# Chunk phase of a state-space layer reordered: the first chunk ahead of the second swap, results in four banks evicted in pairs, constant products between the chunks

**Profile.** How to read it: one execution, slowest core, us unless ns; L and a number is a source line. 1 busy time by engine, 2 the same in 40 slices (tenths; PEclk the granted TensorE clock), 3 DMA queues, 4 the chain that set the end, 5 groups by cost and what they waited for, 6 DMA issues and landing times. The chain is left out here.

```text
span 217.5 us, 4100 instructions; the slowest of 8 cores (216.7 to 217.5 us)
## 1 busy us (share of the span) xinstructions
PE 183.5 (84%) x1451; PEld 155.7 (72%) x1451; DVE 130.8 (60%) x401; ACT 143.0 (66%) x355; POOL 146.2 (67%) x127
## 2 busy tenths in 40 slices
PE   0097009657999999999999899999989999999995
PEld 0042004656898888998898898989967788888894
DVE  3999978457467396017346677677576263881611
ACT  6998993999759762628578878958958806750000
POOL 4000999899990999991917997997997984651000
PEclk9999655955699999999999999999999999999999
DMA  5970500000485005650099960640494005000202
GB/s 103 319 270 2 187 6 0 3 0 2 139 247 199 0 2 193 194 194 0 3 270 310 318 264 3 214 178 0 157 279 152 3 0 193 2 3 0 80 19 96
DMA packets 4628, 25.02 MB, mean 115 GB/s; under 512 B 640, under 2 KB 1024, under 8 KB 2048
## 3 DMA queue, kind: packets, MB, share of 16 engines
q1 hardware_dynamic: 4608, 24.76, 35.0%
HBM read 23.71 MB, written 1.05 MB: 114 GB/s over the span
## 5 line engine op out<-in xcount | busy, mean ns | idle before, releaser
L179 POOL TENSOR_TENSOR w_low<-w_raw,w_high 128x512 fp32r<-128x512 f32 x72 | 94.0, 1343 | 22.5 <-ACT w_high L164 22.5
L164 ACT CAST w_high<-w_raw 128x2048 fp32r<-128x2048 f32 x20 | 37.9, 1903 | 0.1
L373 POOL TENSOR_TENSOR s_w<-s_g,s_e 128x512 f32<-128x512 f32 x16 | 21.7, 1383 | 19.3 <-DVE s_g L501 18.3
L946 PE MATMUL banks<-x_high,w_low 128*128 128x256 f32 x128 | 33.0, 295 | 0.0
L946 PE MATMUL banks<-x_high,w_high 128*128 128x256 f32 x128 | 31.5, 282 | 0.0
L1159 ACT ACTIVATE at_scores<-at_scores,at_minima 128x128 f32<-128x128 f32 x64 | 24.8, 391 | 6.2 <-DVE at_minima L1262 6.2
L946 PEld LDWEIGHTS banks<-x_high,w_low 128*128 128x128 f32 x128 | 24.4, 190 | 1.4 <-issue 1.2
L946 PEld LDWEIGHTS banks<-x_high,w_high 128*128 128x128 f32 x128 | 24.4, 191 | 0.1
L710 PEld LDWEIGHTS banks<-s_w,s_v 128*64 128x64 f32 x256 | 15.4, 210 | 7.2 <-issue 7.0
L710 PE MATMUL banks<-s_w,s_v 128*64 128x64 f32 x256 | 16.3, 297 | 4.9 <-ACT h L603 4.9
L946 PE MATMUL banks<-x_low,w_high 128*128 128x256 f32 x128 | 17.9, 283 | 0.0
(11 more groups left out here) (206 smaller groups left out, 432.3 us busy)
## 6 DMA issues: line engine op xcount, KB each, us to landing
w_raw<-weights SPq DMA_DIRECT2D x20, 1024.0 KB, 7.9
out<-ff_result SPq DMA_DIRECT2D x3, 256.0 KB, 2.4
ff_lora_a_gate<-la_gate SPq DMA_DIRECT2D x1, 544.0 KB, 8.5
at_out_b<-out_b SPq DMA_DIRECT2D x1, 512.0 KB, 4.5
ff_base_b<-base_b SPq DMA_DIRECT2D x1, 512.0 KB, 5.6
ff_lora_b<-lora_bt SPq DMA_DIRECT2D x1, 512.0 KB, 9.3
s_pack<-pack SPq DMA_DIRECT2D x1, 448.0 KB, 5.3
out<-ff_result SPq DMA_DIRECT2D x2, 128.0 KB, 1.7
```

The source lines that it names most:

```text
L164: nc.scalar.copy(M.high[k][:, :], M.raw[k][:, :]).then_inc(S.w_high, 1)
L179: ins = nc.gpsimd.tensor_tensor(out=M.low[k][:, piece], in0=M.raw[k][:, piece], in1=M.high[k][:, piece].bitcast(F32), op=ALU.subtract)
L373: ins = ptt(out=w[:, r, :, :, :], in0=spread(G[:, :, chunk(k)].rearrange("p c s -> p s c"), 3, NA), in1=spread(E[:, :, chunk(k)].rearrange ...
L946: ins = nc.tensor.matmul(*operands, start=(m == 0), stop=(m == ALL3 - 1))
```

**Old kernel.**

| | before |
|---|---|
| time, median of 3 runs | 219.26 us |
| the profiled execution's own time | 219.23 us |
| its span on the slowest core (core 4) | 217.5 us (all cores 216.7 to 217.5) |
| busy: PE, DVE, ACT, POOL | 183.5, 130.8, 143.0, 146.2 us |
| granted TensorE clock, mean over the span, core 4 | 0.937 |
| granted clock from 31.0 to 36.8 us; from 45.2 to 56.4 us | 0.50; 0.50 |
| one warm-up product with `mean_w`, mean | 936 ns |

**Task.**

```python
def s4d(log_dt, C, B, inv_A_real, A_imag, L):       # H, N = 128, 64; L = 1024
    dt = exp(log_dt)
    Cc, Bc = C[..., 0] + 1j * C[..., 1], B[..., 0] + 1j * B[..., 1]
    A = -exp(inv_A_real) + 1j * A_imag
    dtA = A * dt[:, None]
    Cc = Bc[None] * Cc * (exp(dtA) - 1.0) / A
    V = exp(dtA[:, :, None] * arange(L))
    return 2.0 * einsum('chn,hnl->chl', Cc, V).real

h = s4d(log_dt, x, B, inv_A_real, A_imag, 1024)      # 16 x 128 x 1024
h = h + attention(layernorm(h), w_qkv, b_qkv, w_out, b_out)
h = h + ffn(layernorm(h), gate_w, base_w, base_b, lora_A, lora_B)
```

**Patch.** The second swap moves behind the first chunk's products and its halves of `E` get two banks of their own; the chunks' results go round four banks, and ScalarE evicts them two at a time (the last two singly). The orders of ScalarE and VectorE are written out: roundings come earlier against sines and evictions, one weight cast moves from behind the second swap's copy to ahead of it, another moves down between the last two sines, and a third goes ahead of the last two evictions; the first copy of `E2` comes four decays later. TensorE gets three products with the constant `mean_w` ahead of the first chunk and one ahead of each of the last two, whose results are overwritten. A second way of adding the two parts of `W`, not used before, goes (left out here).

```diff
@@ -38,10 +38,10 @@
 NCH = SEQ // SC
 NM = NB // 2
 NV, NW, NR = 4, 4, 2
-NEAR, FIRST_COPY = 29, 37
-APART = ()
+NEAR, FIRST_COPY = 29, 41
 NQ = 4
 WARM_UP = 5
+IDLE_PRODUCTS = 3
 HS = SEQ // 2
 
 UNIT = 2048
@@ -232,8 +232,12 @@
     whole_e = [V[k][:, :, :].rearrange("p b s -> p (b s)").rearrange("p (a s) -> p a s", a=NA) for k in (1, 3)]
     inv_a, log_dt, aim, br, bi = (inp[:, k, :] for k in range(5))
     both_x = inp[:, 5:5 + 2 * CB, :].rearrange("p (r c) s -> p r c s", r=2)
-    turned_e = banks[:, 0:2, :].rearrange("p q (a s) -> p (q a) s", s=HS)
-    LN_BANK, OUT_BANK = (4, 3), (3, 2)
+
+    def e_banks(h):
+        return banks[:, 2 * h:2 * h + 2, :]
+
+    turned_e = e_banks(1).rearrange("p q (a s) -> p (q a) s", s=HS)
+    LN_BANK, OUT_BANK = (4, 3), (0, 1, 2, 3)
     mean_at, var_at, nwt, rec = ([banks[:, bank, n * P:(n + 1) * P] for bank in LN_BANK] for n in range(4))
 
     in_sem, rest_in, consts, cols = sem("in"), sem("rest_in"), sem("consts"), sem("cols")
...
@@ -290,13 +294,15 @@
 
     def out_at(k):
 
-        return banks[:, OUT_BANK[k % 2], :].rearrange("p (q r x) -> p q r x", q=SC // 2, r=2)
-
-    def leaving(k, odd_s, odd_a, part=0):
-
-        src = out_at(k)[odd_s * NB:(odd_s + 1) * NB, :, part, :].rearrange("p q (c a e) -> p q c a e", c=CB, e=2)[:, :, :, :, odd_a]
-        dst = M.H[odd_a * NB:(odd_a + 1) * NB, :, :, chunk(k)].rearrange("p a c (q e) -> p q c a e", e=2)[:, :, :, :, odd_s]
-        return dst, src
+        return banks[:, OUT_BANK[k % 4], :].rearrange("p (q r x) -> p q r x", q=SC // 2, r=2)
+
+    def leaving(k, n, odd_s, odd_a):
+
+        at = OUT_BANK[k % 4]
+        out = banks[odd_s * NB:(odd_s + 1) * NB, at:at + n, :].rearrange("p k (q r x) -> p (k q) r x", q=SC // 2, r=2)
+        src = out[:, :, 0, :].rearrange("p q (c a e) -> p q c a e", c=CB, e=2)[:, :, :, :, odd_a]
+        tokens = M.H[odd_a * NB:(odd_a + 1) * NB, :, :, k * SC:(k + n) * SC]
+        return tokens.rearrange("p a c (q e) -> p q c a e", e=2)[:, :, :, :, odd_s], src
 
     def half_of(t, h):
 
...
@@ -546,29 +542,38 @@
             dve.wait_ge(x_high, h + 1)
             tt(normed_half(M.XL[:, :, :], h), half_of(M.cen, h), normed_half(M.XH[:, :, :].bitcast(F32), h), ALU.subtract).then_inc(x_low, 1)
 
-        for k in range(3):
-            add_turns(k)
+        add_turns(0)
+        add_turns(1)
         dve.wait_ge(e2_ready, 1)
         turn_e(1, turned_e)
+        add_turns(2)
         after(e_turned)
         frac(1, turned_e)
         wrap(0)
         wrap(1)
         dve.wait_ge(decayed, 1)
         multiply(0)
+        add_turns(3)
         wrap(2)
         decay_e(1)
-        for k in range(NCH - 1):
-            if k + 3 < NCH:
-                add_turns(k + 3)
-            multiply(k + 1)
-            if k + 3 < NCH:
-                wrap(k + 3)
-            if k == NCH - 3:
-                mean_off(0)
+        wrap(3)
+        multiply(1)
+        add_turns(4)
+        multiply(2)
+        wrap(4)
+        add_turns(5)
+        multiply(3)
+        add_turns(6)
+        wrap(5)
+        multiply(4)
+        add_turns(7)
+        multiply(5)
+        wrap(6)
+        wrap(7)
+        mean_off(0)
+        multiply(6)
+        multiply(7)
         scale(0)
-        for k in APART:
-            add_second_part(k)
         dve.wait_ge(filled, NCH)
         low_part(0)
         mean_off(1)
@@ -582,7 +587,7 @@
             act.wait_ge(swapped, h + 1)
             act.wait_ge(e1_ready, h + 1)
             nc.scalar.copy(channels(E2, h).rearrange("p (q a) s -> p q a s", q=2),
-                           banks[:, 0:2, :].rearrange("p q (a s) -> p q a s", s=HS)).then_inc(e2_ready, 1)
+                           e_banks(h).rearrange("p q (a s) -> p q a s", s=HS)).then_inc(e2_ready, 1)
 
         def rounds(k):
             act.wait_ge(summed, k + 1)
@@ -594,14 +599,13 @@
             act.wait_ge(wrapped, k + 1)
             nc.scalar.activation(turns(k), turns(k), ACT.Sin, scale=-TWO_PI).then_inc(sined, 1)
 
-        def leave(k):
-
-
-            act.wait_ge(filled, k + 1)
+        def leave(k, n):
+
+            act.wait_ge(filled, k + n)
             for odd_s in range(2):
                 for odd_a in range(2):
-                    ins = nc.scalar.copy(*leaving(k, odd_s, odd_a))
-            ins.then_inc(freed, 1)
+                    ins = nc.scalar.copy(*leaving(k, n, odd_s, odd_a))
+            ins.then_inc(freed, n)
 
         def square(h):
             act.wait_ge(centred, h + 1)
@@ -638,34 +642,37 @@
             ins = decay(b)
             if b == FIRST_COPY:
                 e_swapped(0)
-            if b == NB - 6:
-                rounds(0)
         ins.then_inc(decayed, 1)
+        rounds(0)
         rounds(1)
         sines(0)
-        rounds(2)
         act.wait_ge(frac_e, 2)
         nc.scalar.activation(turned_e, turned_e, ACT.Sin, scale=-TWO_PI).then_inc(sin_e, 1)
+        rounds(2)
+        rounds(3)
         sines(1)
+        weight_high(nc, act, M, S, 0)
         sines(2)
-        for k in range(NCH - 3):
-            rounds(k + 3)
-            if k == 0:
-                e_swapped(1)
-                weight_high(nc, act, M, S, 0)
-            else:
-                leave(k - 1)
-            if k == 2:
-                weight_high(nc, act, M, S, 1)
-            sines(k + 3)
-        leave(NCH - 4)
+        e_swapped(1)
+        rounds(4)
+        sines(3)
+        sines(4)
+        rounds(5)
+        leave(0, 2)
+        rounds(6)
+        sines(5)
+        leave(2, 2)
+        rounds(7)
+        sines(6)
+        weight_high(nc, act, M, S, 1)
+        sines(7)
         nc.scalar.activation(M.spare[:, :], M.phase[:, 0:1], ACT.Sqrt)
         square(0)
-        leave(NCH - 3)
+        leave(4, 2)
         root(0)
-        leave(NCH - 2)
-        leave(NCH - 1)
         weight_high(nc, act, M, S, 2)
+        leave(6, 1)
+        leave(7, 1)
         weight_high(nc, act, M, S, 3)
         square(1)
         weight_high(nc, act, M, S, 4)
@@ -677,14 +684,13 @@
         pe.wait_ge(consts, 3)
 
         pe.wait_ge(u_ready, 1)
-        for n in range(WARM_UP):
-            nc.tensor.matmul(banks[:, 3, :], M.mean_w[:, :], spread(M.mean_w[:, :], 1, 4), start=True, stop=True)
+        def constant_product(bank):
+            nc.tensor.matmul(banks[:, bank, :], M.mean_w[:, :], spread(M.mean_w[:, :], 1, 4), start=True, stop=True)
+
         def swap_halves(h):
             pe.wait_ge(e1_ready, h + 1)
-            if h:
-                pe.wait_ge(e2_ready, h)
             for q in range(2):
-                ins = nc.tensor.matmul(banks[:, q, :], M.swap[:, :],
+                ins = nc.tensor.matmul(e_banks(h)[:, q, :], M.swap[:, :],
                                        channels(E1, h)[:, q * NA // 2:(q + 1) * NA // 2, :], start=True, stop=True)
             ins.then_inc(swapped, 1)
 
@@ -694,29 +700,51 @@
                                        start=(d == 0), stop=(d == DK - 1))
             ins.then_inc(done, 1)
 
-        swap_halves(0)
-        swap_halves(1)
-        for k in range(NCH):
+        def free_bank(k):
+
+            if k >= 4:
+                pe.wait_ge(freed, k // 2 * 2 - 2)
+
+        def products(k):
             pe.wait_ge(v_ready, k + 1)
             pe.wait_ge(parts, k + 1)
-            if k >= 2:
-                pe.wait_ge(freed, k - 1)
+            if k == 2:
+                pe.wait_ge(e2_ready, 2)
+            free_bank(k)
             for q in range(SC // 2):
 
 
                 for e in range(2):
-                    both = W[k % NW][:, :, 2 * q + e, :, :].rearrange("p r c a -> p r (c a)")
-                    cols_w = both if k in APART else spread(both[:, 0, :], 1, 2)
-                    ins = nc.tensor.matmul(out_at(k)[e * NB:(e + 1) * NB, q, :, :], V[k % NV][:, :, 2 * q + e], cols_w,
+                    both = W[k % NW][:, 0, 2 * q + e, :, :].rearrange("p c a -> p (c a)")
+                    ins = nc.tensor.matmul(out_at(k)[e * NB:(e + 1) * NB, q, :, :], V[k % NV][:, :, 2 * q + e], spread(both, 1, 2),
                                            start=True, stop=True, tile_position=(0, e * NB))
             ins.then_inc(filled, 1)
-            if k == NCH // 2:
-                pe.wait_ge(freed, NCH // 2)
-                pe.wait_ge(summed, NCH)
-                average(M.H, 0, mean_at, averaged)
-            if k == NCH - 3:
-                pe.wait_ge(squared, 1)
-                average(M.sq, 0, var_at, varied)
+
+        for n in range(WARM_UP):
+            constant_product(OUT_BANK[3])
+        swap_halves(0)
+        pe.wait_ge(e2_ready, 1)
+        if IDLE_PRODUCTS:
+            pe.wait_ge(decayed, 1)
+        for n in range(IDLE_PRODUCTS):
+            constant_product(OUT_BANK[0])
+        products(0)
+        swap_halves(1)
+        for k in range(1, 5):
+            products(k)
+        pe.wait_ge(freed, 4)
+        pe.wait_ge(summed, NCH)
+        average(M.H, 0, mean_at, averaged)
+        products(5)
+        pe.wait_ge(squared, 1)
```

(15 more changed lines are left out.)

**After the run.** The edit saved 1.5% of the run time.

The changed kernel takes 216.12 us (median of 4 runs, 215.36 to 216.22) beside 219.27 us of the kernel before: a ratio of 0.985, interval 0.9826 to 0.9873. It is faster by 3.15 us, 1.5%. The profiled execution took 216.22 us.

The account below looks back on a forecast made before the run. TensorE's projections bound the kernel; their start was to move from 64.67 to about 61 us, 3.5 to 4 us earlier, cut to 3.2 us for late evictions or roundings: 216.0 us, 214.3 to 218.2 us in 8 of 10 cases.

Parts of the forecast that it names:

- The bound: TensorE bounds the projections, busy 80 to 120 us; starting them before 64.67 us moves the end almost one for one.
- The fourth eviction and the mean's start: Chunk phase: ScalarE's fourth eviction at about 46 us, the first average on TensorE at 46 to 50 us.
- GpSimd's 1.06 us wait: GpSimd's wait for the first chunk's product goes with that chunk before the second swap; last sum ends near 54.1 us.
- The stretch behind the mean: Average at slow 3.78 us, fifth-index chunk to 52, variance to 55, last two chunks with constant products to about 61 us.
- a late eviction or rounding: Allowance for an eviction pair or rounding coming late, taken off the 3.5 to 4 us, leaving 3.2 us gain.
- the way to a slower kernel: Mean and variance chain waits for ScalarE, constant products add 1.8 us; projections about 1 us later, 220.3 us; slower 0.05.
- The cost of the two late constant products: Two constant products at the last two chunks, now on the path, about 0.9 us each like the earlier warm-up ones.

**Why the prediction was right, and where a step missed.**

The forecast was 216.0 us, faster, and 216.12 us was measured. The main cause is the order of ScalarE and VectorE together with the four banks. Before, each rounding stood behind a sine, and often a cast or an eviction, on ScalarE: VectorE waited 6.1 us for roundings, and the fourth eviction ended at 52.5 us. Lines of the kernel before, slowest core:

```profile
37.83 1.90 ACT L164 CAST w_high<-w_raw 128x2048 fp32r<-128x2048 f32 x1
...
39.63 0.58 ACT L595 ACTIVATE banks<-banks 128x512 f32<-128x512 f32 x1
40.15 0.67 ACT L591 ACTIVATE s_rounded<-banks,round_and_quarter 128x512 f32<-128x512 f32 x1
...
40.85 0.69 DVE L461 SCALAR_TENSOR_TENSOR banks<-s_rounded,banks 128x512 f32<-128x512 f32 x1 [3.50 <-ACT s_rounded L591]
...
50.92 1.61 ACT L603 COPY h<-banks 64x128 f32<-64x128 f32 x4
...
58.77 2.05 PE L693 MATMUL banks<-squares,mean_w 128*128 128x128 f32 x16 [0.44 <-ACT squares L608]
```

After the change that wait is 1.0 us, and the first mean begins at 45.1 us instead of 52.6. With the old order of these two engines, single evictions and everything else of the change the kernel took 221.17 us and the mean began at 52.4 us again. With the new order but two banks it took 218.94 us: TensorE waited 6.9 us for evictions. Neither alone brings much while the two constant products ahead of the last two chunks (the late ones) are in. What pairing the evictions brings by itself was not run.

**The bound was right.** The forecast said that the projections' start sets the end. On the slowest core they began 3.0 us earlier, and the span became 3.0 us shorter; with the two late constant products left out it was 6.4 us for both.

**The fourth eviction and the mean's start were right to a microsecond**: forecast at 46 us, measured at 45.1.

**GpSimd was rightly put off the path, but the gain of the first chunk ahead was read wrongly.** The forecast named GpSimd's 1.06 us wait as what goes when the first chunk runs ahead of the second swap, with its last sum then at 54.1 us (55.3 - 1.06 is 54.3; measured 54.5). The wait goes, yet GpSimd ends 5 us before the last chunk's products begin. The forecast had no term for the clock of the swap, nor for the three constant products ahead of the first chunk. With the second swap put back ahead of the first chunk the kernel took 217.00 us, 0.9 us more, and the trace puts it on TensorE's clock: the swap took 3.68 us on the slowest core, nearly all at half clock, and 1.98 us on a core where it ran at full clock and the mean came no later than after the change.

**The stretch behind the mean came out near in its sum, on the slowest core by other terms, and that is luck.** The forecast had the mean at half clock (3.78 us), the variance at full clock, and the projections at 61 us. Five of the eight cores had the clock just so (mean 3.57 to 3.78 us, variance 2.05 us), and on these the projections began earlier still, at 59.1 to 59.6 us. On the slowest core the mean ran at full clock (2.05 us), TensorE then waited 1.9 us for the squares, and the variance took 3.78 us: 61.66 us. On the other seven cores the projections began at 58.8 to 59.6 us, and their spans are 2.2 us or more shorter. The forecast took some off for a late eviction or rounding and came to 3.2 us of gain; it fits because one core had the clock low in the wrong place, not because an eviction came late.

The wrong place is the variance, since a slow mean was nearly hidden by ScalarE. Lines of the slowest core after the change:

```profile
46.19 1.89 ACT L164 CAST w_high<-w_raw 128x2048 fp32r<-128x2048 f32 x1
...
47.20 1.22 DVE L519 TENSOR_TENSOR centred<-h,banks 128x1024 f32<-128x1024 f32 x1 [0.70 <-PE banks L699]
...
48.58 1.28 ACT L669 ACT_TABLE_LOAD   x1
...
49.98 1.04 ACT L612 ACTIVATE squares<-centred 128x1024 f32<-128x1024 f32 x1
```

VectorE had the centred values ready at 48.4 us (47.20 + 1.22), but ScalarE had a weight cast, a sine and a table load to do before it took the squares at 49.98 us. So the variance began 6.0 us after the mean (51.07 - 45.11), beside 6.2 us before (58.77 - 52.59), though the mean took 1.7 us less. On the five cores with the mean at half clock it began at 51.2 to 51.6 us, on the three others at 50.9 to 51.1 us. The forecast named this wait for ScalarE, with its cast between the sines, as a part of the way to a slower kernel.

**The cost of the two late constant products was sized too small.** The forecast put 1.8 us for them on the path, 0.9 us each. That price was misread: 936 ns is the mean of one of ten matmul records, the five warm-up products had two records each, and together they took 7.6 us, 1.5 us for one. On the path one product took 0.95 to 1.06 us at full clock and 1.84 us at half clock, from its start to that of the next chunk. On the slowest core the two took 2.9 us (56.49 - 54.65 and 59.64 - 58.58). Without them the kernel took 212.72 us, 3.4 us less. From the start of the variance to the projections it is 10.6 us with them and 7.4 us without on a core whose variance ran mostly at half clock (61.66 - 51.07 and 58.25 - 50.90). They gave nothing back: without them, on the slowest core, the clock granted to the chunks' own products was 0.95 and to the projections 1.00. So the order and the banks, with the first chunk ahead and the early products, bring 6.55 us (219.27 - 212.72), and the late products lose 3.4 us of it. The way to a slower kernel that was named rested on these two products and on the wait for ScalarE; both were real, but the mean came so much earlier that it did not turn the result.

By the Trainium skill (TensorE: Matmul & The Clock Gate, Part 1) the monitor that gates TensorE's clock runs freely and does not start with the kernel, so that the place where the level changes differs from run to run. The trace is in keeping with it, though it shows the cores of one execution and not two runs: with the same program core 1 had the variance at half clock (3.78 us) and core 4 at full clock (2.05 us).

**What to carry to other kernels.**

Where several engines pass chunks round, look for the engine whose program order holds the others up (here VectorE's 6.1 us of waits for roundings), put the short operations that release others first, and give the results enough buffers that the order can hold: the old order with four banks and single evictions took 221.17 us and the new one with two banks 218.94 us, beside 216.12 us with both. A constant product that is to keep the clock up belongs where TensorE waits anyway; the three ahead of the first chunk stood mostly in a wait and gained 0.4 us (measured without the two others), the two ahead of the last chunks stood on the path and cost 3.4 us. Price such a product from its start to the next instruction's start, not by the mean of its records. With eight cores look at all of them: the time is that of the core whose clock falls at the worst place, and in the profiled execution the median core (212.2 us, beside 214.5 us of the slowest) alone would have promised about 2 us more.

**What the runs showed of the hardware that was not expected.**

One program gave three patterns on the cores of one execution: the mean at half clock (3.57 to 3.78 us) and the variance at full clock (2.05 us) on five of them, the mean partly at half clock (2.66 and 2.67 us) on two, and on the eighth the mean at 2.05 us and the variance at 3.78 us. The projections began at 58.8 to 59.6 us on the seven and at 61.7 us on the eighth. In the kernel before, all eight cores had the mean at 3.5 to 3.8 us and the variance at 2.05 us, and their spans lay within 0.8 us.

An eviction of two banks with four copies of 64 x 256 took 2.4 to 2.6 us, that of one bank with four copies of 64 x 128 1.5 to 1.6 us: a pair saves about 0.6 us of ScalarE's time.
